# Cross attention with top-32 selection and a mixture of experts: TensorE's loop written out, two exponentials exchanged, one MATCH_REPLACE moved behind the next tile's first MAX8

## The diff under test

TensorE no longer goes through `walk`: its 72 steps (64 tiles and 8 more) are all written out, while ScalarE, VectorE, GpSimd and SyncE keep the loop. On VectorE the MATCH_REPLACE of a tile's fourth round is issued in the next step, behind that step's first MAX8, and counts on a semaphore of its own. On ScalarE exp(score) comes first, and exp(rest) with the exponentials of the 32 best second; at the last tile of a batch (j = 3) the second stands behind the first copies for the next batch, where exp(score) stood.

```diff
--- before.py
+++ after.py
@@ -81,7 +81,7 @@
     CHUNKS = [(0, 512), (512, HALF), (HALF, HALF + PART), (HALF + PART, SP)]
     HALVINGS = D.bit_length() - 1
 
-    TK = 2 * ROUNDS
+    TK = 2 * ROUNDS - 1
     RK = 11
     LNK, LNK2 = 4, 5
     PREP_TURNS = DC * NG + 2 * DC
@@ -263,6 +263,7 @@
         s_scored = sem("scores_in_psum")
         s_score = sem("scores_copied")
         s_topk = sem("topk_step")
+        s_last = sem("last_eight_replaced")
         s_exp = sem("exps_done")
         s_masked = sem("prob_masked")
         s_turn = sem("turned")
@@ -760,15 +761,16 @@
                 def exp_rest():
                     if live(t, 1, NT):
                         q = (j - 1) % 2
-                        act.wait_ge(s_topk, t * TK - 1)
+                        act.wait_ge(s_topk, t * TK)
                         nc.scalar.activation(best_exp[:], best[:, q, :], ACT.Exp, bias=negmax[:, q:q + 1],
                                              accum_out=best_sum[:, q:q + 1]).then_inc(s_bsum, 1)
-                        act.wait_ge(s_topk, t * TK)
+                        act.wait_ge(s_last, t)
                         nc.scalar.activation(rest[:, q, :], rest[:, q, :], ACT.Exp, bias=negmax[:, q:q + 1]).then_inc(s_exp, 1)
 
                 def exp_score():
                     if live(t, 1, NT):
                         q = (j - 1) % 2
+                        act.wait_ge(s_topk, t * TK - TK + 2)
                         nc.scalar.activation(prob, score[:, q, :], ACT.Exp, bias=negmax[:, q:q + 1]).then_inc(s_exp, 1)
 
                 for g in GROUPS[:2]:
@@ -777,9 +779,9 @@
                     if i + 2 < NG:
                         copy_probT(GROUPS[i + 2])
                     beside(i)
-                exp_rest()
+                exp_score()
                 if j != 3:
-                    exp_score()
+                    exp_rest()
                 if j == 1 and live(b, 2, B):
                     act.wait_ge(s_shift, b * 2 - 2)
                     nc.scalar.activation(rexp[:], rexp[:], ACT.Exp).then_inc(s_rexp, 1)
@@ -958,6 +960,12 @@
                     dve.wait_ge(s_place, b * 2 + 2)
                     nc.vector.tensor_reduce(slot[:, mt, :], onehot[:], AX_X, ALU.add).then_inc(s_route, 1)
 
+            def last_replace(t, q):
+
+                dve.wait_ge(s_topk, t * TK + TK)
+                dve.sem_inc(s_held["dve"], 1)
+                nc.vector.match_replace(rest[:, q, :], best[:, q, 8 * ROUNDS - 8:8 * ROUNDS], rest[:, q, :], GONE).then_inc(s_last, 1)
+
             def step(t, b, j, par):
                 def beside(i):
 
@@ -984,6 +992,9 @@
                     dve.sem_inc(s_held["dve"], 1)
                     nc.vector.max(best[:, q, 0:8], score[:, q, :]).then_inc(s_topk, 1)
                     beside(0)
+                if live(t, 1, NT):
+                    last_replace(t - 1, (j - 1) % 2)
+                if live(t, 0, NT):
                     if since(t, 2):
 
                         dve.wait_ge(s_exp, t * 2 - 2)
@@ -998,9 +1009,10 @@
                         dve.sem_inc(s_held["dve"], 1)
                         nc.vector.max(b8, rest[:, q, :]).then_inc(s_topk, 1)
                         beside(2 * n)
-                        dve.wait_ge(s_topk, k0 + 2 * n + 1)
-                        dve.sem_inc(s_held["dve"], 1)
-                        nc.vector.match_replace(rest[:, q, :], b8, rest[:, q, :], GONE).then_inc(s_topk, 1)
+                        if n < ROUNDS - 1:
+                            dve.wait_ge(s_topk, k0 + 2 * n + 1)
+                            dve.sem_inc(s_held["dve"], 1)
+                            nc.vector.match_replace(rest[:, q, :], b8, rest[:, q, :], GONE).then_inc(s_topk, 1)
                         beside(2 * n + 1)
                 else:
                     for i in range(2 * ROUNDS):
@@ -1347,7 +1359,9 @@
                     pe.wait_ge(s_cum, 5 * B - 4 + TPB)
                     product(scoreP[:, 0:E], [(ones[:], cum[:, TPB, :])]).then_inc(s_count, 1)
 
-            walk(pe, step, turn)
+
+            for t in range(NT + 2 * TPB):
+                step(t, t // TPB, t % TPB, t // TPB % 2)
 
             pe.wait_ge(s_turnread, turn.now())
```

## The computation

```python
# x (16, 512, 256) f32, ctx_1024 (16, 1601, 256) f32
def _read(query, mem_state, top_k, Wq, bq, Wk, bk, Wv, bv, Wo, bo):
    scale = 1.0 / np.sqrt(d)
    q = query @ Wq.T + bq
    k = mem_state @ Wk.T + bk
    v = mem_state @ Wv.T + bv
    scores = jnp.einsum('btd,bsd->bts', q, k) * scale
    vals, idx = jax.lax.top_k(scores, top_k)                    # top_k = 32 of 1601
    masked = jnp.full_like(scores, -jnp.inf)
    scores = masked.at[b_ix, t_ix, idx].set(vals)
    attn = jax.nn.softmax(scores, axis=-1)
    ctx = jnp.einsum('bts,bsd->btd', attn, v)
    return ctx @ Wo.T + bo

def _L0_ffn_ref(x, Wr, Wg, Wu, Wd, Sg, Su, Sd):                 # 16 experts, 2 of them for each token
    shared = jax.nn.silu(xf @ Sg) * (xf @ Su) @ Sd
    probs = jax.nn.softmax(xf @ Wr, axis=-1)
    topk_p, topk_i = jax.lax.top_k(probs, K)
...
    return (routed + shared).reshape(b, s, d)

x = x + _read(_layernorm(x), ctx_1024, 32, ...)
x = x + _L0_ffn_ref(_layernorm(x), ...)
```

## Where the time went without the edit

| | before |
|---|---|
| time, median of 3 runs | 1634.15 us (1632.89 to 1635.14) |
| the profiled execution | 1635.94 us, its span 1634.2 us |
| PE busy | 1510.5 us (92%) |
| PEld busy | 1170.3 us (72%) |
| DVE busy | 1308.0 us (80%) |
| ACT busy | 843.7 us (52%) |
| POOL busy | 715.3 us (44%) |
| mean granted TensorE clock | 0.963 of full speed |

### One profiled run, no edit

How to read it: one execution, slowest core, us unless ns; L and a number is a source line. 1 busy time by engine, 2 the same in 40 slices (tenths; PEclk the granted TensorE clock), 3 DMA queues, 4 the chain that set the end, 5 groups by cost and what they waited for, 6 DMA issues and landing times.

```text
span 1634.2 us, 30760 instructions
## 1 busy us (share of the span) xinstructions
PE 1510.5 (92%) x8549; PEld 1170.3 (72%) x8550; DVE 1308.0 (80%) x2247; ACT 843.7 (52%) x1609; POOL 715.3 (44%) x930
## 2 busy tenths in 40 slices
PE   6789999999899899989989999996399999989997
PEld 4567878778687677767868778776377777755664
DVE  0999999999899989989989999994444444458877
ACT  3446666666566656556656666653154555522211
POOL 3334354655446545555554655545400000037775
PEclk9899999999999999999999999997599999999999
DMA  5001102012020120201202012022554444424444
GB/s 165 1 1 54 50 13 72 27 54 80 15 67 27 55 80 14 67 25 56 80 15 67 27 54 67 14 65 88 178 158 139 147 151 141 129 81 142 144 133 147
DMA packets 111593, 126.19 MB, mean 77 GB/s; under 512 B 10295, under 2 KB 103278, under 8 KB 111470
## 3 DMA queue, kind: packets, MB, share of 16 engines
q1 hardware_dynamic: 77230, 71.08, 14.3%
q0 software_dynamic: 12352, 33.59, 6.6%
q10 hardware_dynamic: 21888, 19.93, 3.6%
HBM read 78.42 MB, written 46.14 MB: 76 GB/s over the span
## 4 chain that ended last, share of the span: by engine, by line
PE 48%; issue 27%; DVE 20%; ACT 2%; POOL 2%; DVEq 1%; DMA 1%; SPq 0%; ACTq 0%; POOLq 0%
PE scoreP L1180 23%; DVE work L1003 6%; PE pvP L1270 6%; PE outP L1180 4%; PE pvP L1180 4%; DVE work L993 4%; DVE best L985 3%; PE turnP L1180 3%; DVE best L999 3%; PE turnP L1223 2%; PE turnP L1396 2%; POOL expert_in L559 1%; PE turnP L1264 1%; PE scoreP L1409 1%; PE turnP L1425 1%
## 5 line engine op out<-in xcount | busy, mean ns | idle before, releaser
L1270 PE MATMUL pvP<-probT,mem 128*128 128x128 f32 (+1 forms) x3328 | 427.0, 276 | 0.0
L1270 PEld LDWEIGHTS pvP<-probT,mem 128*128 128x128 f32 (+1 forms) x3328 | 405.1, 193 | 3.8 <-ACT probT L756 0.2
L1180 PE MATMUL scoreP<-memT,qT 128*128 128x512 f32 (+1 forms) x1024 | 363.9, 508 | 15.6 <-issue 13.9
L999 DVE MAX8 best<-work 128x8 f32<-128x1601 f32 x192 | 349.7, 1821 | 11.2 <-DVE work L993 3.0
L1003 DVE MATCH_REPLACE8 work<-best,work 128x1601 f32<-128x1601 f32 x192 | 347.6, 1811 | 0.4 <-issue 0.4
L568 POOL TENSOR_TENSOR work<-work 128x1024 f32<-128x1024 f32 (+1 forms) x128 | 220.2, 1741 | 215.7 <-ACT work L772 214.1
L1180 PEld LDWEIGHTS scoreP<-memT,qT 128*128 128x128 f32 x1024 | 191.3, 192 | 166.1 <-issue 142.5
L642 POOL DMA_INDIRECT work<-expert_out,gidx x128 | 126.3, 987 | 330.6 <-issue 311.1
L756 ACT ACTIVATE probT<-turnP 128x512 f32<-128x512 f32 (+1 forms) x256 | 124.8, 514 | 126.8 <-PE turnP L1264 126.7
L985 DVE MAX8 best<-work 128x8 f32<-128x1601 f32 x64 | 116.2, 1816 | 52.4 <-ACT work L733 52.4
L1079 DVE SCALAR_TENSOR_TENSOR xnT<-xnT,scoreP 128x128 f32<-128x128 f32 x144 | 41.4, 287 | 142.8 <-ACT xnT L822 142.8
(11 more groups left out here) (167 smaller groups left out, 2205.9 us busy)
## 6 DMA issues: line engine op xcount, KB each, us to landing
mem<-in_ctx_dram SPq DMA_DIRECT2D x16, 1536.0 KB
mem<-expert_in SPq DMA_DIRECT2D x144, 128.0 KB, 2.0
expert_out<-work ACTq DMA_DIRECT2D x144, 128.0 KB, 1.7
res<-in_x_dram SPq DMA_DIRECT2D x16, 512.0 KB, 7.0
out_dram<-res SPq DMA_DIRECT2D x15, 512.0 KB, 3.3
expert_in<-xn,slot_i POOLq DMA_INDIRECT x128, 2.4
memT<-in_L_ffn_Wd_dram SPq DMA_DIRECT2D x2, 1024.0 KB, 8.3
work<-expert_out,gidx POOLq DMA_INDIRECT x128, 2.8
```

Of the source, the lines that this page charges most:

```text
L999: nc.vector.max(b8, rest[:, q, :]).then_inc(s_topk, 1)
L1180: mm = pe.matmul(to, lhsT, rhs, start=(n == 0), stop=(n == len(terms) - 1))
L1270: mm = pe.matmul(pvP[:, h * P:(h + 1) * P], mem[0:rows(c), mq, c, h * P:(h + 1) * P], probT[0:rows(c), c, :], start=(c == 0), stop=(c == S ...
```

## A guess before measuring

In attention VectorE and TensorE, both almost always busy, were taken to bound the kernel, with TensorE's loop turns idle. Gains 21.5 + 2 + 1.6 less 1.8, about 23 us off 1634, gave 1611 us, 1604 to 1619 in 8 of 10 cases.

## On the chip

Run time went down by 1.3%.

| | before | after |
|---|---|---|
| time, median | 1634.64 us | 1613.99 us (1610.84 to 1614.11) |
| ratio | | 0.987, 95% interval 0.9853 to 0.9887 |
| span of the profiled execution | 1634.2 us | 1609.1 us |
| PE busy / DVE busy | 1510.5 / 1308.0 us | 1496.9 / 1299.2 us |
| first MAX8 of tile 0 to first MAX8 of tile 63 | 1058.0 us (40.74 to 1098.79) | 1035.9 us (41.20 to 1077.08) |

The kernel is 20.7 us faster. In the experts, which the change leaves alone, it took 265.0 us from TensorE's first transposition of `mem` to the shared layer's first where before took 267.7, at a granted clock of 1.00 instead of 0.95 for 70 of these us. So the two spans differ by more than the kernels do.

What follows compares the result with a forecast made beforehand.

Steps and rivals of the forecast that it cites:

- The main cause: Attention, TensorE's loop: four turns idle TensorE 3.62 us, then slow 16 products to 7.34 us instead of 5.55; written out, none.
- 4 x 5.4 = 21.5 us: Attention, four turns of TensorE's loop: 5.4 us lost at each, nearly all of it on the path.
- I count that once, not per tile: VectorE at a batch's start: first MAX8 wants scores 1.81 us earlier and may idle, charged once at 1.8 us.
- 1 to 4 us over 64 tiles: VectorE, moved MATCH_REPLACE: fills the 0.14 us gap between MAX8 and negmax, gaining 1 to 4 us, 2 in the sum.
- The exchange of the exponentials: ScalarE, end of the last tile: exchanging the exponentials takes one of them, 1.6 us, off.
- The way to the other side: TensorE's fetch can't keep pace written out: 40 steps losing 1 us each give 1653 us; held unlikely, slower 0.03.

## Afterwards

### Why the prediction was right, and where some of its steps were not

The change wrote TensorE's program out, moved a tile's last MATCH_REPLACE behind the next tile's first MAX8, and exchanged two exponentials. The prediction was 1611 us (1604 to 1619). The kernel took 1613.99 us, down from 1634.64.

**The main cause held.** The prediction said that the gain is the four turns of TensorE's loop: 3.6 us of wait for its own program at each, then 16 products at a lower rate. Writing TensorE's program out is what made the kernel faster: with nothing else changed it took 1613.45 us, ratio 0.9881 against 0.987 for the full change. With two turns left of four it took 1626.03 us. In the kernel before, the granted clock was 0.57 in the 4 us behind such a wait, between the two levels of 1.2 and 2.4 GHz, and 1.00 ahead of it; in the kernel after no wait stands there and the products take 5.55 us, not 7.34. The Trainium skill, "Runtime: NRT & Kernel Launch", section "Instruction fetch mechanics", says that a taken branch to a target outside of the current window of two pages forces a fetch before the engine goes on. The trace agrees with this as far as it goes: the wait stands at each backward jump (four, 13.9 us in all) and neither at the entry to the loop nor ahead of the scores of the written-out steps. That the wait is a fetch, the trace does not show.

**The term 4 x 5.4 = 21.5 us was too large.** Between the first tile's first MAX8 and the last one's, TensorE written out alone took off 16.4 us, of which 15.6 us belong to the four turns. The prediction read 5.34 us of idle VectorE at a turn and took all of it as gain. But VectorE turns its own loop at the same place, and that takes 1.3 to 1.6 us, hidden as long as the scores came later still. With TensorE written out the trace shows it bare: four waits of VectorE for its own program, 5.9 us. With VectorE written out too they are gone. 5.34 less 1.5 is 3.8 us for a turn, and 133.1 us for a pass of eight tiles instead of 136.9 is what the trace has. By the times, writing TensorE out gave 19.4 us (16.6 to 22.2). The other 3 us lie outside of these tiles, as far as the profiled executions tell: in them the experts, the same code in both, took 264.7 us instead of 267.7, at a granted clock of 1.00 instead of 0.95 for 70 us. What decides this is open: with two turns left the experts took 264.6 us, with the exponentials exchanged as well as TensorE written out 267.6 us.

**"I count that once, not per tile" was wrong.** The prediction saw that the moved MATCH_REPLACE makes the first MAX8 of a tile want its scores 1.8 us earlier, and charged 1.8 us in all, as TensorE hardly ever waited for VectorE. The move made it wait. VectorE's addition of the attention's result to the rows (the residual) reads the one PSUM bank of the output projection. With the move it comes, in a batch's first tile, 12.5 us behind the first MAX8 instead of 10.7, and the bank comes free later by that MATCH_REPLACE. From 100 to 1100 us of the kernel after (us in total, times, longest):

```profile
DVE best L993 <- ACT work L734: 19.0, 14, 1.9
PE outP L1192 <- DVE res L920: 19.6, 21, 3.0
```

TensorE waited 19.6 us for the bank in 21 places (2.4 us in two before, 5.6 us in three with TensorE written out alone). It came to the next batch's scores about 1 us late, and VectorE waited for these at 14 batch starts, 1.1 to 1.9 us each, 19.0 us in all. With the residual one slot earlier in VectorE's step both waits fell to 2.0 and 1.3 us and the kernel took 1597.85 us, 12 us less than the change as it was made. In the trace that is 14.4 us: 10.9 of them are shorter waits ahead of the first MAX8, which is the proof for this chain, and 3.5 are shorter steps between them, which the chain does not explain.

**The gain of the move was under-estimated by about as much.** "1 to 4 us over 64 tiles" was read from one gap of 0.14 us. The four tiles of a batch took 17.17, 16.14 or 16.50, 16.06 and 16.19 or 16.27 us, and take 17.07, 15.96, 15.90 and 15.93 us once the new wait is taken off. Over the 64 tiles, with the MATCH_REPLACE still to come counted in, that is 15.8 us. Of it 6.5 us are idle time of VectorE that went at three places: 1.6 us ahead of `negmax`, the only one that the prediction had, 3.3 us at the end of the fourth round and 1.6 us ahead of the second round's MAX8. Where the rest comes from is not shown. Against the 15.8 us stand 11.9 us of waits: 19.2 us ahead of the first MAX8 instead of the 7.3 us with TensorE written out alone.

**The errors partly cancelled**, and that the sum came out is in part luck. The main term was about 5 us too large. The move was to bring 2 us and to cost 1.8 us; it brought 15.8 us and cost 11.9. So on top of TensorE written out, the two other edits brought 3.9 us between the first and the last tile (1037.7 against 1041.6 us) and nothing that the times can hold apart. With TensorE still in its loop they brought no gain: the kernel was slower, 1640.03 us against 1632.1 us, ratio 1.0044 (1.0028 to 1.006), and took 3.3 us more between these tiles.

**The exchange of the exponentials** was to take 1.6 us off the end of the last tile. With it and the written-out TensorE alone the time was 1616.79 us, not apart from the kernel without it. The end of the last tile does not show it either. From that tile's first MAX8 to the first transposition of an expert's rows the profiled executions took 76.6, 77.2, 77.3 and 74.0 us without the exchange, and 75.9, 75.9, 77.4 and 73.5 us with it. What does go with it stands at the other end: a wait of VectorE for scores at the second batch's start, 2.3 us before and 1.5 us in the three others without the exchange, is in none of the four with it.

**The way to the other side** was a fetch that can't keep up with a program written out. There is no sign of it: in no kernel with TensorE written out does it wait for its own program ahead of a score. With TensorE alone written out the profile has four other waits of 1.1 to 1.3 us under "issue", the name for a wait whose cause it doesn't show, ahead of the products of the experts' counts. Each ends 0.1 us after GpSimd has made the sums that these products wait for (at 475.00 us, the sums at 474.90), so they are not of TensorE's program.

### What to carry to other kernels

Here two engines turned their loops at the same place, and the profile showed only the longer of their waits: 5.3 us at a turn, and 1.5 us under it. Removing one uncovers the next, so take the difference between the two as the gain, not the whole wait. And when an operation is moved on an engine that others wait for, look at what stands behind it in the same step and frees a buffer: here 1.8 us of MATCH_REPLACE put ahead of a 0.47 us addition made TensorE late once a batch, and with the addition one slot up the kernel was 12 us faster.

### What the runs showed of the hardware

A backward jump cost TensorE 3.3 to 4.3 us of wait here, and VectorE 1.3 to 1.7 us, with loop bodies of eight steps. After a wait of 3.62 us TensorE's next 16 products took 7.34 us instead of 5.55; after one of 4.30 us they took 8.36 us. So a turn costs TensorE up to 7.1 us. This is the turn in the kernel with the moved work and TensorE in its loop:

```profile
572.43 8.36 PE L1192 MATMUL scoreP<-memT,qT 128*128 128x512 f32 x16 [4.30 <-issue]
...
581.80 1.83 DVE L993 MAX8 best<-work 128x8 f32<-128x1601 f32 x1 [8.48 <-ACT work L734]
```

Not expected either: with VectorE's program written out too, its four waits at the turns (5.9 us) were gone, but the stretch from the first to the last tile's first MAX8 became only 3.2 us shorter. Eight regular tiles took 131.6 us with the loop and without it, the waits at the turns left out. Single tiles at no regular distance took 0.1 to 0.4 us longer.
